# Third norm, weights' fold and context turns as units of the last block of a Flamingo kernel

### What does this kernel compute?

```
def _L1_xattn_ref(image_features, text_features, Wq, bq, Wk, bk, Wv, bv):
    query = jnp.einsum('bqi,ih->bqh', image_features, Wq) + bq
    key = jnp.einsum('bkt,th->bkh', text_features, Wk) + bk
    value = jnp.einsum('bkt,th->bkh', text_features, Wv) + bv
    scale = 1.0 / jnp.sqrt(jnp.asarray(HID, query.dtype))
    scores = jnp.einsum('bqh,bkh->bqk', query, key) * scale
    weights = jax.nn.softmax(scores, axis=-1)
    attended = jnp.einsum('bqk,bkh->bqh', weights, value)
    return attended
...
def _layer(x, wqkv, qs, ksc, wo, lg, lb, w1, b1, w2, b2):      # L1_ffn, run twice
    h = shift_token(x)
    q, k, v = jnp.split(h @ wqkv, 3, axis=-1)
    ...
    q = l2norm(q) * qs
    k = l2norm(k) * ksc
    q, k = rotary_xpos(q, k)
    o = local_attention(q, k, v)          # 8 heads of 64, windows of 64 tokens
    x = x + o.transpose(0, 2, 1, 3).reshape(b, n, INNER) @ wo
    h = shift_token(x)
    h = (h - h.mean(-1, keepdims=True)) / jnp.sqrt(h.var(-1, keepdims=True) + 1e-05) * lg + lb
    a, g = jnp.split(h @ w1 + b1, 2, axis=-1)
    return x + (a * jax.nn.gelu(g, approximate=False)) @ w2 + b2
...
# second layer
x = x + tanh(g_xattn[1]) * _L1_xattn_ref(_layernorm(x), ctx, ...)
x = x + tanh(g_ffn[1]) * _L1_ffn_ref(_layernorm(x), ...)
```

### What does the change do?

The block `ln3` is gone. Its work is now units in the lists of the last block: `L3`, `R3`, `X3` (the norm of one sequence), `WT`, `WC`, `WF`, `WD` (the fold of the weights), `TF`, `FH`, `FL` (the turn of one chunk of the context, its rounded part, its remainder) and `XT`, `XC`, `QK`, `QH`, `QL` (the folded queries of one sequence). The first scores are listed after all chunks and queries of sequence 0 and one chunk of sequence 1; the other three chunks of sequence 1 come beside the cross attention of tile 0. The context rows have a 97th column of ones, set by GpSimd in the block of the experts. So the turned context gets its row of ones by the turn, in place of four memsets of one row by 1601, and the product of weights and context gives the sum of the weights in its last column, in place of the sum that the exponentials accumulated and the unit `DN`. All four lists are written anew. Copies out of PSUM and vector units change engines: in both layers together VectorE hands seven of its eight `KM` and three of its eight `SM` to GpSimd and four of its twelve `PO` to ScalarE, and it takes eleven copies from ScalarE (four `KE`, three `QE`, three `OO`, one `VO`). Many semaphores are split, one for each part, so that the new order can be told apart. Parts of transformer units of sequence 0 (`A0.0.0`, `P.0.0.0`) now stand between the cross attention's units of tiles 2 and 3.

```diff
-        self.ctx_rows = [s.sb(f"ctx{b}", [P, KT, DC]) for b in range(B)]
-        self.e = {n: s.sem(n) for n in ("weights_in", "zeroed", "cleared")}
+
+        self.ctx_rows = [s.sb(f"ctx{b}", [P, KT, DA]) for b in range(B)]
+        self.e = {n: s.sem(n) for n in ("weights_in", "ones_set")}
         self.ctx_in = [s.sem(f"ctx_in{b}") for b in range(B)]
...
+        def gpsimd(pool):
+            for b in range(B):
+                pool.memset(self.ctx_rows[b][:, :, DC:DA], 1.0).then_inc(e["ones_set"], 1)
+
+        return {"sync": sync, "gpsimd": gpsimd}
...
-        FILLS, EARLY, AHEAD = len(self.FILLS), 2, 4
-        between, after = range(self.TURN_BANKS, self.TURN_BANKS + EARLY), range(self.TURN_BANKS + EARLY, FILLS)
-
-        def gpsimd(pool):
-            for part, one in ((self.ctxT[0][1], 0.0), (self.ctxT[1][0], 1.0), (self.ctxT[1][1], 0.0)):
-                pool.memset(part[DC:DA, 0:NK].bitcast(F32), one)
-            for oT in self.oT:
-                ins = pool.memset(oT[DC:DA, :], 1.0)
-            ins.then_inc(self.e["cleared"], 1)
...
-        def meanwhile(dve):
-            for f in range(EARLY):
-                self.low(dve, f)
...
 TENSOR_ORDER = """
-    SC.0.0 SC.0.1 SC.0.2 SC.0.3 SC.1.0 TW.0.0:0 SC.1.1 TW.0.1:1 SC.1.2 VA.0.0:2 SC.1.3 TW.0.2:3 VA.0.1 TW.0.3:0 VA.0.2 SC.2.0 VA.0.3 SC.2.1 TW.1.0:1
-    SC.2.2 TW.1.1:3 VA.1.0:0 OE.0:1 SC.2.3 VA.1.1 Y.0:2 TW.1.2:3 SC.3.0 TW.1.3:1 SC.3.1 TW.2.0:2 SC.3.2 TW.2.1:3 SC.3.3 VA.1.2 TW.2.2:1 VA.1.3
-    TW.2.3:2 VA.2.0:3 OE.1:1 VA.2.1 TW.3.0:0 VA.2.2 Y.1:2 VA.2.3 TW.3.1:1 VA.3.0:0 TW.3.2:2 VA.3.1 TW.3.3:3 VA.3.2 OE.2:1 A0.0.0:2 VA.3.3 Y.2:3 OE.3:1
-    Y.3:0 P.0.0.0:3 P.0.0.1:1 P.0.0.2:2 P.0.0.3:0 P.0.0.4:3 A0.0.1:3 P.0.0.5:1 TK.0.0.0:2 P.0.1.0:1 TQ.0.0.0:2 P.0.1.1:3 S.0.0.0 TK.0.0.1:2 P.0.1.2:0
-    P.0.1.3:1 TQ.0.0.1:2 P.0.1.4:2 P.0.1.5:3 PT.0.0.0:0 S.0.0.1 TQ.0.1.0:2 TK.0.1.0:3 PT.0.0.1:0 TK.0.1.1:2 S.0.1.0 PV.0.0.0:3 TQ.0.1.1:0 PT.0.0.2:1
-    S.0.0.2 PT.0.0.3:2 OT.0.0.0:3 PT.0.1.0:1 PT.0.1.1:0 S.0.1.1 PV.0.1.0:2 WO.0.0.0:1 PT.0.0.4:3 OT.0.1.0:0 PT.0.0.5:2 S.0.1.2 PV.0.0.1:1 PT.0.1.2:3
-    WO.0.1.0:0 OT.0.0.1:2 PT.0.1.3:1 PT.0.1.4:3 WO.0.0.1:0 PT.0.1.5:2 CC.0.0:1 PV.0.1.1:3 C2.0.0:0 OT.0.1.1:2 F.0.0.0:1 WO.0.1.1:0 F.0.0.1:3 CC.0.1:2
...
+    WT:0 TF.0.0:1 TF.0.1:2 TF.0.2:3 WF:0 XT.0:0 TF.0.3:1 QK.0:0 TF.1.0:2 XT.1:3 SC.0.0 SC.0.1 SC.0.2 SC.0.3 QK.1:0 TF.1.1:1 TF.1.2:3 TF.1.3:2 SC.1.0
+    TW.0.0:0 SC.1.1 TW.0.1:1 SC.1.2 TW.0.2:0 TW.0.3:1 VA.0.0:3 SC.1.3 VA.0.1 VA.0.2 TW.1.0:1 TW.1.1:2 SC.2.0 SC.2.1 SC.2.2 TW.1.2:0 TW.1.3:1 SC.2.3
+    VA.0.3 VA.1.0:2 VA.1.1 OE.0:1 VA.1.2 VA.1.3 Y.0:0 SC.3.0 OE.1:3 TW.2.0:1 TW.2.1:2 Y.1:0 TW.2.2:3 VA.2.0:1 VA.2.1 SC.3.1 SC.3.2 A0.0.0:2 SC.3.3
+    TW.2.3:0 VA.2.2 VA.2.3 TW.3.0:3 P.0.0.0:0 TW.3.1:2 TW.3.2:1 VA.3.0:3 P.0.0.1:2 VA.3.1 P.0.0.2:0 VA.3.2 TW.3.3:1 P.0.0.5:2 VA.3.3 OE.2:1 TK.0.0.0:0
+    Y.2:2 OE.3:1 P.0.0.3:3 Y.3:0 TQ.0.0.0:2 P.0.0.4:1 S.0.0.0 A0.0.1:0 TK.0.0.1:2 TQ.0.0.1:1 P.0.1.0:3 P.0.1.1:0 P.0.1.5:1 PT.0.0.1:2 S.0.0.1
+    PT.0.0.0:2 P.0.1.2:3 P.0.1.3:1 PV.0.0.0:2 P.0.1.4:0 S.0.0.2 TK.0.1.0:3 TQ.0.1.0:0 PT.0.0.3:3 S.0.1.0 PT.0.0.2:0 PT.0.0.4:2 PT.0.0.5:1 TK.0.1.1:3
+    OT.0.0.0:0 TQ.0.1.1:2 PV.0.0.1:1 S.0.1.1 OT.0.0.1:3 WO.0.0.0:2 WO.0.0.1:0 PT.0.1.1:1 PT.0.1.0:3 CC.0.0:2 S.0.1.2 PV.0.1.0:0 PT.0.1.2:1 C2.0.0:3
...
 """
 SCALAR_ORDER = """
-    EX.0.0 EX.0.1 EX.0.2 EX.0.3 EV.0.1 EX.1.0 EX.1.1 EV.0.3 EX.1.2 EX.1.3 EV.1.1 OC.0 EX.2.0 EX.2.1 EX.2.2 EV.1.3 EX.2.3 EV.2.1 EX.3.0 EX.3.1 EV.2.3
-    EX.3.2 OC.1 EX.3.3 KP.0 EV.3.1 EV.3.3 OC.2 HI.0.0 OC.3 KP.1 SQ.0.0.0 SQ.0.0.1 VO.0.0.4 SQ.0.0.2 HI.0.1 SQ.0.0.3 VO.0.0.5 KE.0.0.0 SQ.0.1.0
-    QE.0.0.0 SQ.0.1.1 KE.0.0.1 SQ.0.1.2 QE.0.0.1 E.0.0.0 VO.0.1.4 SQ.0.1.3 VO.0.1.5 QE.0.1.0 KE.0.1.0 PO.0.0.1 E.0.0.1 KE.0.1.1 E.0.1.0 QE.0.1.1
...
+    WC FH.0.0 FH.0.1 FH.0.2 WD XC.0 FH.0.3 QH.0 FH.1.0 XC.1 QH.1 EX.0.0 FH.1.1 EX.0.1 FH.1.2 EX.0.2 FH.1.3 EX.0.3 EV.0.1 EV.0.3 EX.1.0 EX.1.1 EX.1.2
+    EV.1.1 EX.1.3 EV.1.3 EX.2.0 EX.2.1 OC.0 EX.2.2 EX.2.3 OC.1 EV.2.1 KP.0 HI.0.0 EV.2.3 EX.3.0 EX.3.1 EX.3.2 SQ.0.0.0 EV.3.1 EX.3.3 SQ.0.0.1 SQ.0.0.2
+    EV.3.3 VO.0.0.5 OC.2 KE.0.0.0 OC.3 SQ.0.0.3 QE.0.0.0 KP.1 VO.0.0.4 HI.0.1 E.0.0.0 SQ.0.1.0 SQ.0.1.1 PO.0.0.1 VO.0.1.5 PO.0.0.0 SQ.0.1.2 E.0.0.1
+    SQ.0.1.3 VO.0.1.4 KE.0.1.0 QE.0.1.0 E.0.0.2 PO.0.0.3 PO.0.0.2 PO.0.0.4 PO.0.0.5 E.0.1.0 OO.0.0.0 OO.0.0.1 E.0.1.1 PO.0.1.1 E.0.1.2 HN.0.0 PO.0.1.4
+    PO.0.1.5 GE.0.0.0 GE.0.0.1 GE.0.0.2 OO.0.1.1 HI.1.0 SQ.1.0.0 SQ.1.0.1 HN.0.1 SQ.1.0.2 GE.0.1.0 GE.0.1.1 GE.0.1.2 SQ.1.0.3 VO.1.0.4 VO.1.0.5
...
 """
 VECTOR_ORDER = """
-    MT.0.0 MT.0.1 MT.0.2 MT.0.3 MB.0 MT.1.0 EV.0.0 DN.0 MT.1.1 MT.1.2 MT.1.3 MB.1 EV.0.2 MT.2.0 DN.1 MT.2.1 EV.1.0 OR.0 MT.2.2 MT.2.3 MB.2 AX.0 EV.1.2
-    MT.3.0 MT.3.1 DN.2 EV.2.0 MT.3.2 MT.3.3 MB.3 EV.2.2 OR.1 DN.3 EV.3.0 AX.1 OR.2 L4.0 EV.3.2 X4.0 OR.3 AX.2 HL.0.0 AX.3 L4.1 AB.0.0.0 X4.1 SM.0.0.0
-    NR.0.0.0 AB.0.0.1 NR.0.0.1 AB.0.0.2 KM.0.0.0 SM.0.0.1 HL.0.1 KM.0.0.1 NR.0.0.2 AB.0.0.3 NR.0.0.3 NR.0.1.0 AB.0.1.0 MS.0.0.0 AB.0.1.1 SM.0.1.0
-    NR.0.1.1 AB.0.1.2 NR.0.1.2 KM.0.1.0 SM.0.1.1 PO.0.0.0 KM.0.1.1 MS.0.0.1 AB.0.1.3 NR.0.1.3 MS.0.1.0 ON.0.0.0 PO.0.0.2 MS.0.0.2 PO.0.1.0 MS.0.1.1
-    ON.0.1.0 WA.0.0.0 PO.0.0.4 MS.0.1.2 ON.0.0.1 PO.0.1.2 WA.0.1.0 PO.0.1.4 WA.0.0.1 ST.0.0 XN.0.0 ON.0.1.1 WA.0.1.1 HH.0.0.0 HH.0.0.1 ST.0.1 HH.0.0.2
...
+    L3.0 L3.1 X3.0 FL.0.0 X3.1 FL.0.1 FL.0.2 QL.0 FL.0.3 FL.1.0 MT.0.0 MT.0.1 MT.0.2 MT.0.3 MB.0 QL.1 FL.1.1 MT.1.0 EV.0.0 MT.1.1 FL.1.2 MT.1.2 FL.1.3
+    EV.0.2 MT.1.3 MB.1 EV.1.0 MT.2.0 MT.2.1 MT.2.2 EV.1.2 OR.0 MT.2.3 MB.2 OR.1 AX.0 MT.3.0 EV.2.0 AX.1 L4.0 EV.2.2 X4.0 MT.3.1 MT.3.2 MT.3.3 MB.3
+    HL.0.0 OR.2 EV.3.0 NR.0.0.0 AB.0.0.0 EV.3.2 AB.0.0.1 NR.0.0.1 AB.0.0.2 OR.3 SM.0.0.2 AX.2 NR.0.0.2 AX.3 L4.1 AB.0.0.3 X4.1 MS.0.0.0 NR.0.0.3
+    HL.0.1 QE.0.0.1 KE.0.0.1 RD.0.0.0 AB.0.1.0 NR.0.1.0 MS.0.0.1 AB.0.1.1 NR.0.1.1 AB.0.1.2 NR.0.1.2 SM.0.1.2 MS.0.0.2 SM.0.1.1 ON.0.0.0 AB.0.1.3
+    RD.0.0.1 MS.0.1.0 NR.0.1.3 KE.0.1.1 QE.0.1.1 RD.0.1.0 ON.0.0.1 MS.0.1.1 WA.0.0.0 WA.0.0.1 PO.0.1.0 ST.0.0 MS.0.1.2 XN.0.0 ON.0.1.0 PO.0.1.2
...
 """
 GPSIMD_ORDER = """
-    R4.0 R4.1 PW.0.0.0 PW.0.0.1 SM.0.0.2 PW.0.0.2 SM.0.0.3 PW.0.0.3 PW.0.1.0 PW.0.1.1 SM.0.1.2 PW.0.1.2 SM.0.1.3 PW.0.1.3 RS.0.0 RS.0.1 PW.1.0.0
-    PW.1.0.1 PW.1.0.2 PW.1.0.3 SM.1.0.2 SM.1.0.3 PW.1.1.0 PW.1.1.1 PW.1.1.2 SM.1.1.2 SM.1.1.3 PW.1.1.3 RS.1.0 RS.1.1
+    R3.0 R3.1 R4.0 PW.0.0.0 SM.0.0.0 KM.0.0.0 PW.0.0.1 SM.0.0.1 PW.0.0.2 R4.1 KM.0.0.1 SM.0.0.3 PW.0.0.3 SM.0.1.0 PW.0.1.0 KM.0.1.0 PW.0.1.1 PW.0.1.2
+    KM.0.1.1 SM.0.1.3 PW.0.1.3 RS.0.0 RS.0.1 SM.1.0.0 PW.1.0.0 KM.1.0.0 SM.1.0.2 SM.1.0.1 PW.1.0.1 PW.1.0.2 PW.1.0.3 KM.1.0.1 SM.1.1.0 PW.1.1.0
+    PW.1.1.1 KM.1.1.0 SM.1.1.1 PW.1.1.2 SM.1.1.3 PW.1.1.3 RS.1.0 RS.1.1
 """
...
-        placed = Sequence(0, k, w, own(s, 0))
+        seqs = [Sequence(i, k, w, own(s, i)) for i in range(B)]
+        seqs[0].make_room(k, own(s, 0))
         with ExitStack() as inner:
 
             three = Scope(nc, inner, "a3", cleared=False)
             f.make_room(three)
-            layer_norm(k, "ln3", before=f.first_columns, beside=f.folded_queries)
             a = Attention(k, f, three, s)
-        seqs = [placed, Sequence(1, k, w, own(s, 1))]
+        seqs[1].make_room(k, own(s, 1))
...
+        def keys_scaled(eng, q, l, t):
+
+            eng.wait_ge(q.e["power_done"], 4 * l + t + 1)
+            eng.wait_ge(q.e[f"sum_done{t}"], l + 1)
+            eng.tensor_tensor(by_head(q.rotated[t]), by_head(q.rotated[t]),
+                              q.inverse[:, 1, t, :].unsqueeze(2).broadcast_to([P, H4, HD4]), ALU.mult).then_inc(q.e[f"k_unit_done{t}"], 1)
...
+            for b in range(B):
+                for part in f.ctxT[b]:
+                    ins = pool.memset(part[:, NK:NK + NK % 2].bitcast(F32), 0.0)
+            ins.then_inc(a.e["padded"], 1)
+            pool.wait_ge(a.e["padded"], 1)
+            for oT in f.oT:
+                ins = pool.memset(oT[DC:DA, :], 1.0)
+            ins.then_inc(a.e["padded"], 1)
+            pool.wait_ge(a.e["padded"], 2)
...
+                if what == "WT":
+                    pe.transpose(to[:, 0:DA], f.wk[:], k.ident[0:DA, 0:DA])
+                    mm = pe.transpose(to[:, DA:DA + P], f.wq[:], k.ident[:])
+                elif what == "WF":
+                    pe.wait_ge(a.e["turned_out"], 1)
+                    pe.matmul(to[:, 0:DA], f.wqT, f.wkT, start=True, stop=True)
+                    mm = pe.matmul(to[0:DA, DA:DA + 1], f.wkT, f.bq[:], start=True, stop=True)
+                elif what == "TF":
+                    b, c = at
+                    for i, t in enumerate(a.key_tiles(c)):
+                        m = keys_of(t)
+                        mm = pe.transpose(to[0:DA, i * P:i * P + m], f.ctx_rows[b][0:m, t, :], k.ident[0:m, 0:m])
+                elif what == "XT":
+                    q = seqs[at[0]]
+                    pe.wait_ge(q.e["xn_done"], 1)
+                    for t in range(TB):
+                        mm = pe.transpose(to[:, t * P:(t + 1) * P], q.xn[:, t, :], k.ident[:])
```

(115 more changed lines are left out.)

160 lines of the change are left out of this document (65 added, 95 removed).

### Where does the old version spend its time?

The page is one execution under the profiler, slowest core; times in us unless marked ns, Lnnn a source line. Parts: engine busy times, 40 slices in busy tenths (PEclk is TensorE's granted clock), DMA queues, the critical chain, the costliest instruction groups (busy, mean ns, idle before and its releaser), DMA issues. The chain is left out here.

```text
span 481.9 us, 8724 instructions; the slowest of 8 cores (471.3 to 481.9 us)
## 1 busy us (share of the span) xinstructions
PE 428.1 (89%) x3235; PEld 298.8 (62%) x3235; DVE 316.9 (66%) x712; ACT 268.0 (56%) x509; POOL 129.7 (27%) x182
## 2 busy tenths in 40 slices
...
GB/s 100 107 58 32 110 48 64 81 114 50 96 71 31 40 2 4 0 124 248 158 0 1 2 0 1 1 0 3 0 1 0 2 2 1 0 0 1 2 2 22
DMA packets 15324, 19.02 MB, mean 39 GB/s; under 512 B 7055, under 2 KB 12232, under 8 KB 15282
## 3 DMA queue, kind: packets, MB, share of 16 engines
...
HBM read 11.84 MB, written 0.79 MB: 26 GB/s over the span
## 5 line engine op out<-in xcount | busy, mean ns | idle before, releaser
L908 DVE TENSOR_REDUCE a1m_maxima<-a1m_side 128x1 f32<-128x512 f32 (+1 forms) x208 | 126.8, 666 | 30.5 <-PE a1m_side L676 29.9
L850 ACT ACTIVATE a1m_probs<-a1m_score 128x1024 f32<-128x1024 f32 (+1 forms) x104 | 106.3, 1025 | 32.0 <-PE a1m_score L739 31.3
L676 PE MATMUL a1m_side<-a_k,a_q 64*128 64x512 f32 (+1 forms) x256 | 78.4, 431 | 1.3 <-DMA a_k<-a_k_lo 1.3
L739 PE MATMUL a1m_score<-a_q,a_k 64*128 64x256 f32 (+1 forms) x416 | 74.1, 314 | 1.1 <-DMA a_q<-a1m_shift_rows 1.1
L676 PEld LDWEIGHTS a1m_side<-a_k,a_q 64*128 64x128 f32 x256 | 40.4, 196 | 45.1 <-issue 22.0
L770 PE MATMUL a1m_o<-a1m_probs,a_v 128*9 128x256 f32 (+1 forms) x832 | 65.3, 386 | 2.9 <-ACT a1m_oT L857 1.5
L739 PEld LDWEIGHTS a1m_score<-a_q,a_k 64*128 64x128 f32 (+1 forms) x416 | 47.5, 186 | 9.1 <-issue 7.1
L2025 ACT ACTIVATE arena<-e_score,e_bias_s,e_inverse_s 128x128 f32<-128x128 f32 (+1 forms) x64 | 30.2, 506 | 4.7 <-DVE e_bias_s L2152 4.7
L339 POOL DMA_DIRECT2D a_k<-a_k_hi x28 | 14.3, 519 | 67.3 <-ACT a1m_shift_rows L825 61.1
L1798 POOL TENSOR_TENSOR e_inverse_s<-e_norms_s,t_minus_half 128x8 f32<-128x8 f32 x16 | 26.9, 1687 | 18.1 <-DVE e_norms_s L2131 17.6
L1793 POOL TENSOR_TENSOR e_rstd_s<-e_var_s,t_minus_half 128x2 f32<-128x2 f32 x6 | 4.2, 699 | 96.0 <-DVE e_var_s L2058 96.0
...
## 6 DMA issues: line engine op xcount, KB each, us to landing
...
```

The lines of the kernel that those rows point to most:

```text
L676: mm = pe.matmul(side[bank][:, j * width:(j + 1) * width], q4[b][rows, h0 // 2 + p, qt * P:(qt + 1) * P], k4[n % SLOTS][rows, p, at:at + w ...
L739: return pe.matmul(score_ps[step % 2][0:n, cols], k4[g % SLOTS][rows, p, t * P:t * P + n], q4[b][rows, h0 // 2 + p, :], start=True, stop=True)
L850: act.activation(probs[step % NPB][0:n, :], score_ps[step % 2][0:n, :], ACT.Exp, scale=float(HD1) ** -0.5).then_inc(probs_done, 1)
L908: dve.tensor_reduce(to, from_, X, ALU.max).then_inc(max_done, 1)
```

### How fast was the old version?

| | |
|---|---|
| time, median of 3 runs | 480.36 us (476.79 to 482.16) |
| the profiled execution's own time | 483.66 us |
| span of its slowest core (core 1) | 481.9 us |
| spans of all eight cores | 471.3 to 481.9 us |
| busy share: TensorE, VectorE, ScalarE, GpSimd | 89%, 66%, 56%, 27% |
| granted clock of TensorE, mean of core 1 | 0.911 |
| block `ln3`, first instruction to first score of the last block | 289.1 to 303.5 us |
| last block | 303.5 us to the end |

### Faster or slower?

Faster: a run takes 5.1% less time than it did.

The changed kernel takes 456.52 us (median of 4 runs), the kernel before 481.26 us in the same comparison: a ratio of 0.949, 95% interval 0.944 to 0.955, so about 24 us less. The prediction was 471 us, 463 to 478 us. The profiled execution took 454.69 us, the span of its slowest core (core 2) is 452.8 us, and all eight spans lie between 446.0 and 452.8 us.

The account below looks back on a forecast made before the run. It took the third norm's chain and layer 0's rotation and norms, with VectorE nearly full, as the stretches that matter. Sum: 6 - 1.5 + 0 + 4.5 = 9 us gained, so about 471 us, range 463 to 478 us.

Parts of the forecast that it names:

- The earlier first score: Third norm's block: first score about 8 us after the start instead of 14.3 us, a gain of 6 us.
- The work pushed into the cross attention: Cross attention, TensorE busy throughout: sequence 1's turns and queries cost 1.5 us, net of the dropped accumulation.
- The overlap: Sequence 0's transformer units start inside the cross attention, VectorE free for 8.75 of 23 us: 4.5 us gained at the end.
- The stretches bound by TensorE stay: Stretches whose time TensorE sets were claimed to stay as they were; no gain counted.
- layer 0's rotation: Layer 0's stretch of rotation and norms, VectorE busy 22.65 of 23 us: counted as 0 us gain.
- Nothing for the new shares: Both layers: about 2 us leave VectorE, but ten more GpSimd units may take back what they give; counted 0.
- The way to the other side: GpSimd becomes the chain: ten units add 12.7 us, half the overlap is lost, 486 us; slower by over 1%: chance 0.05.

### Why was the prediction right in direction and too small in size?

The prediction said 471 us and "faster"; the kernel took 456.5 us, a ratio of 0.949. Its sum was 6 us for an earlier first score, minus 1.5 us for work pushed into the cross attention, nothing for the new shares of the engines, 4.5 us for the transformer's start inside the cross attention, and nothing elsewhere: 9 us. About 24 us were gained, 23.5 us of it between the end of the experts' block and the end.

**The main cause.** Some 70% of the gain is the new order of the transformer's units together with the new engines for its copies. The traces have, as the median of eight cores, 193.6 us from the end of the experts' block to the end before and 170.1 us after. With the new head and cross attention but every transformer unit in the old order and on its old engine, it was 186.4 us (ratio of times to the kernel before 0.988), so the head (the third norm and the cross attention) gives about 6 to 7 us.

The other 16.3 us (18 us by the ratios, 0.988 against 0.949) come from the lists. 7.8 us of them depend on units of sequence 0 that fill the cross attention's free time (with these held back it was 177.9 us, ratio 0.976). The stretch between layer 0's and layer 1's second norm took 67.6 us before and 58.0 us after, 9.6 us less, of which about 2 are work that only moved ahead of it. With the new order on the old engines that stretch took 63.6 us, and the ratio was 0.972; with the old order on the new engines it took 73.4 us, and the ratio was 1.012.

On core 5 TensorE was idle for 35.1 us behind the experts' block before, 30.5 us with the new head alone and 20.2 us after, and its busy time fell from 157.9 to 155.8 and 150.3 us at a granted clock of 0.92, 0.94 and 0.96. So about two thirds of what the lists gave are waits of TensorE, and the rest is shorter work at a better clock.

**The earlier first score: right.** The prediction had 6 us, the first score came 6.8 us earlier (15.3 to 8.5 us after the experts' block). That the one-row memsets made the normalisation long was right too as far as the traces show it: four tiles took 4.49 us beside GpSimd's memsets, and 0.60 and 0.59 us in two parts without them. The Trainium skill, "SBUF — State Buffer", section "SBUF: two separate sides", says that GpSimd and a VectorE operation of one of the fast forms take a shared pair of ports by turns, each for a whole instruction. By that rule the trace agrees: 1.12 us for a tile beside the memsets, 0.30 us without.

**The work pushed into the cross attention: right in number, by luck.** The prediction gave back 1.5 us for the turns and queries of sequence 1 there. The end of the cross attention moved 5.6 us where the first score moved 6.8, so 1.2 us were given back. But that was the price of the transformer units that now stand there too. Without them the cross attention ended at 42.5 us, 8.8 us earlier than before: with the turns in it and the accumulation gone it became 2.0 us shorter, not 1.5 us longer.

**The overlap: right mechanism, half the size.** Sequence 0's transformer units start inside the cross attention; the prediction saw 8.75 us of VectorE's time free in 23 us of it and let 4.5 us of that reach the end. The first product of the rotation came 9.5 us earlier with the overlap than without it (37.8 against 47.3 us), and the end 7.8 us earlier by the traces. Only about 2 us of it were taken back later. In the gap that it closes no engine was full, and TensorE's clock was 0.68 besides. The term to be taken was most of the earlier start, not half of the free time.

**"The stretches bound by TensorE stay": this step failed.** The prediction put nothing for every stretch but the third norm, the cross attention and layer 0's rotation. It rested on busy shares and never opened layer 1. There, before the change, TensorE waited 3.32 us for two scalings at the end of VectorE's list, worked 1.71 of 6 us, and then ran 6 us without a pause at a granted clock of 0.57, most of it at the lower of the clock's two levels (1.2 of 2.4 GHz). A wait of 3.3 us for these scalings stands in the traces of all eight cores. After the change TensorE works at least 4.47 of 6 us in the same stretch at a clock of 1.00. So a reordering that leaves VectorE as full as it was (5.89 of 6 us before, 5.81 after) gains twice: in the wait, and in the clock behind it. In place of nothing the stretch between the two norms gave 9.6 us, about 2 of them moved work. The Trainium skill, "TensorE: Matmul & The Clock Gate", section "What's actually happening", has the clock at half rate when TensorE has been idle. This trace agrees: the mean clock was 0.86 in the 6 us in which TensorE worked 1.71 us, and 0.57 in the 6 us behind them.

**Nothing for the new shares: right for the sums within what the times tell, wrong for the copies.** The prediction reasoned that a unit on GpSimd takes from VectorE what it gives, and that seven copies more on VectorE are a cost that the ten units fewer pay for. With only the sums and scalings put back on their old engines the ratio was 0.948, not to be told from 0.949 (the traces show the end 3.3 us later). But with only the copies put back it was 0.961, and the end came 6.3 us later: this is for fourteen copies that go from ScalarE to the fuller VectorE and seven that go the other way. Their price is not the 0.68 us each on VectorE. The longest wait shows why: on ScalarE a copy stands in a row behind eight exponentials (393.6 to 397.1 us in that trace), while a PSUM bank, TensorE (3.90 us) and the squares wait for it. In sum the rotation's products waited for the squares for 0.3 us in the changed kernel and for 4.7 us with the copies put back.

**The way to the other side: real, but not in this order.** The prediction's rival was GpSimd as the chain, at 486 us. With the new shares in the old order GpSimd was busy 6.00 of 6 us in layer 1, VectorE waited 6.6 us for its sums, TensorE 9.8 us for its scalings, and the kernel took 482.2 us. The new order starts these units earlier relative to who reads them.

**What stays open.** How much of the stretch between the two norms is wait and how much is clock is read from traces and not set apart by a run. That the new order is good on its own was tested with the moved units placed by their times in the traces; a better placing on the old engines may give some of the 9.9 us that the shares are worth here by the traces, and a better placing of the new engines' units in the old order might not cost 5.6 us. No run put back the ones column or the memsets alone.
